# Two attention layers with routed feed-forwards: projections and loads two steps ahead, and the position table added by VectorE in all five score units

### Which function is being tuned?

```python
xn = _layernorm(x)
x = x + _L0_attn_ref(xn, ...) + _L0_ffn_ref(xn, ...)
xn = _layernorm(x)
x = x + _L1_attn_ref(xn, ...) + _L1_ffn_ref(xn, ...)

# L0 attention: causal; scores are clipped to -10..10 before the mask
scores = clip(einsum('bhtd,bhsd->bhts', q, k) * SCALE, -10, 10) + mask
out = einsum('bhts,bhsd->bhtd', softmax(scores), v);  out @ Wout.T
# L0 feed-forward: top 1 of 8 experts, at most 512 tokens for an expert (the rest get 0)
# L1 attention: 38 offsets back from each token, a bias by head and offset, a gate
scores = q . k[n - off] * scale + pos_bias[off, h];  alpha = softmax(scores)
(alpha . v) * sigmoid(x @ Wgate.T + bgate) @ Wout.T + bout
# L1 feed-forward: top 2 of 8 experts (128 -> 512 -> 128, gelu) plus a shared expert
```

### Which lines change?

Before the loops, step 1 (and the first layer's step 2 up to the normalised tokens) is now prepared too; inside them, step s + 2 is projected, spread and loaded while step s is scored (`xnT` gets two buffers, and the load goes to the end of the step's queue). The normalised tokens are written straight into their store `XN`, without a copy by DMA. The position tables are built in DRAM in step 1, loaded in step 2 and split by GpSimd in steps 4 and 5 (before: ahead of step 1's spread, and in steps 1 and 3). The second slot table's fill is gone, since dropped tokens now read row 0 with a gate of zero, and the other fill is divided between the layers. In the second layer VectorE adds the table in all five units, so that the identity products of units 2 and 4 fall away.

```diff
-ADDED = (0, 1, 3)
+ADDED = (0, 1, 2, 3, 4)
-    y_slots0 = nc.dram_tensor("y_slots0", (2 * B * T, D), F32, kind="Internal").ap()
+    y_slots0 = nc.dram_tensor("y_slots0", (B * T, D), F32, kind="Internal").ap()
-        xnT = sb("xnT", [P, SC])
+        xnT = [sb(f"xnT{u}", [P, SC]) for u in range(2)]
+        def normal_tile(step, t):
+            return XN[:, step % NS * ST + t, :]
...
 # SyncE, first layer
-            keep(0)
             spread(0)
             load(0)
             sp.dma_start(X[:, 2 * ST:NT, :], x_tiles[:, 2 * ST:NT, :]).then_inc(x_rest, 16)
-            sp.wait_ge(lines_done, 1)
-            for a in range(2):
-                sp.dma_start(scr_line ..., tables ...).then_inc(lines_in, 16)
-            sp.wait_ge(lines_in, 32)
-            load_table(query_table, 1, query_table_in)
-            load_table(key_table, 0, key_table_in)
+            spread(1)
+            load(1)
...
             def body(s, first, last):
-                if s + 1 < NS:
-                    keep(s + 1)
-                    spread(s + 1)
-                    load(s + 1)
-                    fill_slots(s + 1)
+                if s + 2 < NS:
+                    spread(s + 2)
+                fill_slots(s * CAP, CAP)
+                if s == 1:
+                    sp.wait_ge(lines_done, 1)
+                    for a in range(2):
+                        sp.dma_start(scr_line ..., tables ...).then_inc(lines_in, 16)
+                if s == 2:
+                    sp.wait_ge(lines_in, 32)
+                    load_table(query_table, 1, query_table_in)
+                    load_table(key_table, 0, key_table_in)
+                if s + 2 < NS:
+                    load(s + 2)
...
 # SyncE, second layer
             def body1(s, first, last):
                 n = 2 * s
-                if not last:
-                    keep(s + 1)
-                    spread(s + 1)
-                    load(s + 1)
+                if s + 2 < 2 * NS:
+                    spread(s + 2)
                 load_maxima(n + 1 - B)
+                rows = (BLOCKS * SLOTS - B * T) // NS
+                fill_slots(B * T + (s - NS) * rows, rows)
                 if not last:
                     load_maxima(n + 2 - B)
+                if s + 2 < 2 * NS:
+                    load(s + 2)
...
 # GpSimd
-                if s in (1, 3):
-                    split_tables(s // 2)
+                if s in (4, 5):
+                    split_tables(s - 4)
...
 # VectorE, before the first layer's loop
             normalise(1)
+            split(1)
+            dve.wait_ge(x_rest, 32)
+            moments_of(2)
+            normalise(2)
...
 # VectorE, first layer's step
-                if not last:
-                    split(s + 1)
+                if s + 2 < NS:
+                    split(s + 2)
...
 # TensorE, first layer's step (ScalarE likewise)
-                if not last:
-                    project(s + 1)
+                if s + 2 < NS:
+                    project(s + 2)
...
 # TensorE, second layer's step (ScalarE likewise)
-                    project(s + 1)
+                if s + 2 < 2 * NS:
+                    project(s + 2)
+                else:
+                    pe.wait_ge(negT_done, m + 1)
```

More of the change, by code:

```diff
@@ L312, in spread @@
                 if layer[0]:
-                    sp.dma_start(scr_x[at], xnT[:]).then_inc(xnT_kept, 16)
+                    sp.dma_start(scr_x[at], xnT[step % 2][:]).then_inc(xnT_kept, 16)
                 sp.wait_ge(scratch_in, 192 * (step + 1))
[L316 to L320, removed]
             def load(step):
@@ L350, in _, with fill_slots @@
             sp.dma_start(X[:, 2 * ST:NT, :], x_tiles[:, 2 * ST:NT, :]).then_inc(x_rest, 16)
-            sp.wait_ge(lines_done, 1)
-            for a in range(2):
[L353 to L356, removed]
-            sp.wait_ge(lines_in, 32)
-            load_table(query_table, 1, query_table_in)
-            load_table(key_table, 0, key_table_in)
[L361 to L365, removed]
+            spread(1)
+            load(1)
+            def fill_slots(first, rows):
+                sp.dma_start(x_slots[first:first + rows, :].rearrange("(a p) d -> p a d", p=P),
+                             spread_over(ones_sq, [[P, P], [0, rows // P], [1, D]])).then_inc(spare_in, 16)
             sp.wait_ge(consts, 5)
-            fill_slots(0)
             for h2 in range(2):
@@ L405, in _ @@
                              x0_all[:, i * quarter:(i + 1) * quarter].rearrange("p (a d) -> p a d", d=D)).then_inc(y0_stored, 16)
-            keep(NS)
             spread(NS)
             load(NS)
+            spread(NS + 1)
+            load(NS + 1)
             load_maxima(0)
@@ L656, in normalise @@
                 dve.wait_ge(newt, 4 * step + 4)
-                if step:
-                    dve.wait_ge(xn_kept, 16 * step)
-                    dve.wait_ge(xn_turned, step)
                 for t in range(ST):
-                    last = dve.tensor_scalar(xn[:, t, :], tokens(step, t),
+                    last = dve.tensor_scalar(normal_tile(step, t), tokens(step, t),
                                              moments[:, t, 0:1], rstd[:, t:t + 1], ALU.subtract, ALU.mult)
@@ L949, in _ @@
             normalise(NS + 1)
+            split(NS + 1)
             for i in range(UNITS):
@@ L952, in _ @@
             negate(0)
+            stream(2)
+            moments_of(NS + 2)
+            normalise(NS + 2)
             def choose():
@@ L1025, in body1 @@
                     add_bias(n + u, 1)
-                    if u == 0 and not last:
-                        split(s + 1)
+                    if u == 0 and s + 2 < 2 * NS:
+                        split(s + 2)
                     if last and u == 0:
@@ L1031, in body1 @@
                         finish(1 - u, n + u - 1)
-                    if u and s + 2 < 2 * NS:
-                        stream(s + 2 - NS)
-                        moments_of(s + 2)
+                    if u and s + 3 < 2 * NS:
+                        stream(s + 3 - NS)
+                        moments_of(s + 3)
                     if ranks:
@@ L1037, in body1 @@
                     add_bias(n + u, 2)
-                    if u and s + 2 < 2 * NS:
-                        normalise(s + 2)
+                    if u and s + 3 < 2 * NS:
+                        normalise(s + 3)
                     if ranks:
@@ L1152, in _, with turn @@
                            wT0[:, 2, :].rearrange("p (n a d) -> p a n d", a=2, n=PAIRS), ACT.Copy).then_inc(wt_done, 1)
-            def turn(step, first):
+            def turn(step):
                 act.wait_ge(xn_turned, step + 1)
[L1156 to L1160, removed]
+                if step >= 2:
+                    act.wait_ge(v_ps, 2 * (step - 1))
+                if step >= NS + 2:
+                    act.wait_ge(xnT_kept, 16 * (step - NS - 1))
+                act.activation(xnT[step % 2][:], psA[:], ACT.Copy).then_inc(xnT_done, 1)
             def project(step, first):
@@ L1203, in _ @@
             layer = [0]
-            turn(0, True)
+            turn(0)
             project(0, True)
             values_out(0)
+            turn(1)
+            project(1, False)
             act.wait_ge(wt1_ps, 1)
@@ L1232, in body @@
                 exps(n, 2)
-                if not last:
-                    turn(s + 1, False)
+                if s + 2 < NS:
+                    turn(s + 2)
                 exps(n, 3)
-                if not last:
-                    project(s + 1, False)
+                if s + 2 < NS:
+                    project(s + 2, False)
                 exps(n, 4)
@@ L1290, in exps1 @@
                     act.activation(probs[i].rearrange("p (a c) -> p a c", a=2), psS[1][:], ACT.Exp).then_inc(exp_done, 1)
-            turn(NS, False)
+            turn(NS)
             project(NS, False)
@@ L1295, in _ @@
             values_out(NS)
+            turn(NS + 1)
+            project(NS + 1, False)
             maxima_out(0)
@@ L1364, in turn @@
                 for t in range(ST):
-                    last = pe.transpose(psA[:, t * P:(t + 1) * P], xn[:, t, :], ident[:])
+                    last = pe.transpose(psA[:, t * P:(t + 1) * P], normal_tile(step, t), ident[:])
                 last.then_inc(xn_turned, 1)
@@ L1370, in project, with value_product @@
                 w = wT1 if layer[0] else wT0
-                pe.matmul(psA[:], w[:, 0, :], xnT[:], start=True, stop=True).then_inc(q_ps, 1)
-                pe.matmul(psB[:], w[:, 1, :], xnT[:], start=True, stop=True).then_inc(k_ps, 1)
-            def value_product(u, ps, wv, biased_too):
+                pe.matmul(psA[:], w[:, 0, :], xnT[step % 2][:], start=True, stop=True).then_inc(q_ps, 1)
+                pe.matmul(psB[:], w[:, 1, :], xnT[step % 2][:], start=True, stop=True).then_inc(k_ps, 1)
+            def value_product(step, u, ps, wv, biased_too):
                 for h2 in range(2):
@@ L1387, in value_product @@
                     at = u * T + t * P
```

(37 more changed lines are left out.)

67 lines of the change are left out of this document (36 added, 31 removed).

### What does the profiler show before the change?

One profiled execution on the slowest core, in us unless ns is written; L12 is line 12 of the kernel. 1 busy time (PEld: TensorE's weight loads), 2 busy tenths in 40 slices (PEclk: granted clock), 3 DMA queues, 4 the chain that ended last, 5 costly groups with the idle time before them and its releaser, 6 DMA issues.

```text
span 1269.6 us, 26687 instructions
## 1 busy us (share of the span) xinstructions
PE 870.1 (69%) x10898; PEld 646.8 (51%) x10898; DVE 584.4 (46%) x1287; ACT 332.7 (26%) x555; POOL 288.5 (23%) x278
## 2 busy tenths in 40 slices
PE   3514676776604467798788888798572299999990
PEld 2413554555404246565656565566451178888650
DVE  5413768667703243656464646554751022222242
ACT  2302333344201112222222222222120033333330
POOL 4100316111462200202020202000077400000575
PEclk8756878788856668888978897988887599999995
DMA  4985566665124504141423132323011266666332
GB/s 123 148 171 129 119 139 138 138 138 130 39 73 116 130 26 94 37 92 47 82 59 70 49 80 65 64 64 56 2 62 51 76 186 185 192 188 184 91 101 76
DMA packets 129907, 127.30 MB, mean 100 GB/s; under 512 B 12611, under 2 KB 113424, under 8 KB 126736
## 3 DMA queue, kind: packets, MB, share of 16 engines
q1 hardware_dynamic: 123664, 113.26, 37.6%
q0 software_dynamic: 6144, 12.60, 3.5%
HBM read 68.28 MB, written 52.94 MB: 95 GB/s over the span
## 4 chain that ended last, share of the span: by engine, by line
PE 27%; DMA 23%; SPq 16%; POOL 13%; DVE 12%; issue 9%; ACT 1%; POOLq 0%; DVEq 0%; ACTq 0%
DMA ks<-scr_k 12%; SPq L306 8%; PE psN L1454 7%; POOL x_slots L602 5%; POOL tables L623 5%; PE psS L1631 5%; DMA tables<-in_L_ffn_w 4%; PE psS L1624 3%; PE psN L1790 3%; DMA scr_k<-k_parts 3%; POOL x_slots L555 3%; PE psS L1417 3%; DMA scr_line<-tables 2%; SPq L329 2%; DVE wide_all L889 2%
## 5 line engine op out<-in xcount | busy, mean ns | idle before, releaser
L896 DVE TENSOR_REDUCE granules<-psS 128x16 f32<-128x1024 f32 x80 | 97.9, 1224 | 217.7 <-PE psS L1631 184.1
L1417 PE MATMUL psS<-qs,ks 48*64 48x256 bf16 (+7 forms) x2048 | 113.6, 251 | 110.5 <-DMA ks<-scr_k 97.0
L1417 PEld LDWEIGHTS psS<-qs,ks 48*64 48x64 bf16 (+1 forms) x2048 | 91.6, 116 | 139.8 <-DMA ks<-scr_k 84.4
L686 DVE SCALAR_TENSOR_TENSOR wide_all<-wide_all,cap 128x1024 f32<-128x1024 f32 x80 | 107.4, 1359 | 101.1 <-ACT wide_all L1200 100.8
L1454 PE MATMUL psN<-wide_all,vals 128*32 128x192 f32 (+3 forms) x2048 | 135.8, 342 | 8.7 <-DVE wide_all L686 8.7
L1200 ACT ACTIVATE wide_all<-psS 128x1024 f32<-128x1024 f32 x80 | 81.5, 1024 | 187.8 <-PE psS L1417 187.8
L1454 PE MATMUL psN<-wide_all,ones_pad 128*32 128x192 f32 (+3 forms) x2048 | 127.0, 331 | 0.0
L1624 PE MATMUL psS<-ks,qs 48*64 48x128 bf16 (+3 forms) x1024 | 61.9, 267 | 89.4 <-DVE granules L896 46.5
L1286 ACT ACTIVATE wide_all<-wide_all 128x1024 f32<-128x1024 f32 x48 | 50.7, 1057 | 269.1 <-DVE wide_all L889 269.1
L1624 PEld LDWEIGHTS psS<-ks,qs 48*64 48x64 bf16 x1024 | 49.8, 125 | 115.3 <-DVE granules L896 51.0
L623 POOL DMA_INDIRECT tables<-y_slots,slots_at x64 | 61.1, 955 | 200.6 <-DMA y_slots<-tables 181.4
(11 more groups left out here) (253 smaller groups left out, 1252.1 us busy)
## 6 DMA issues: line engine op xcount, KB each, us to landing
tables<-in_L_ffn_w SPq DMA_DIRECT2D x80, 256.0 KB, 3.1
qs<-scr_q SPq DMA_DIRECT2D x32, 384.0 KB, 5.7
ks<-scr_k SPq DMA_DIRECT2D x32, 384.0 KB, 9.2
scr_q<-q_parts SPq DMA_DIRECT2D x32, 192.0 KB, 2.8
scr_k<-k_parts SPq DMA_DIRECT2D x32, 192.0 KB, 2.8
x_slots<-ones_sq SPq DMA_DIRECT2D x8, 640.0 KB, 12.0
tables<-x_slots SPq DMA_DIRECT2D x40, 128.0 KB, 2.2
y_slots<-tables SPq DMA_DIRECT2D x40, 128.0 KB, 3.0
```

Of the source, the lines that this page charges most:

```text
L686: dve.scalar_tensor_tensor(out=to, in0=to, scalar=CLIP_LO, in1=top, op0=ALU.max, op1=ALU.min).then_inc(clipped, 1)
L896: dve.tensor_reduce(out=granules[:, 16 * i:16 * (i + 1)], in_=psS[0][:].rearrange("p a (g c) -> p (a g) c", c=BLK), axis=AX.X, op=ALU.max) ...
L1417: last = pe.matmul(ps[r:r + BLK, w, at:at + width], kb[r:r + rows, p, t0 + BLK * b:t0 + BLK * (b + 1)], qb[r:r + rows, p, t0 + BLK * b:t0 ...
```

### How fast was the old version?

| | before |
|---|---|
| time, median of 3 runs | 1268.34 us (1267.52 to 1269.44) |
| profiled execution, time / span | 1271.36 us / 1269.6 us |
| TensorE busy (matmul) | 870.1 us, 69% |
| VectorE busy | 584.4 us, 46% |
| ScalarE busy | 332.7 us, 26% |
| GpSimd busy | 288.5 us, 23% |
| chain that ended last, by engine | PE 27%, DMA 23%, SyncE's queue 16%, POOL 13%, DVE 12%, issue 9% |
| chain, costliest line | reads of `ks` from DRAM, 12% |

### What was expected?

Both attention layers were taken as bounded by a chain (projection, split, spread, load, next scores), not a full engine. Gains of 33 + 38 + 25 + 27 = 123 us gave about 1145 us, range 1115 to 1180 us.

### Did it help?

Change in run time: -9.1%.

The changed kernel takes 1154.72 us, the median of four runs (1150.11 to 1155.66), against 1268.89 us of the kernel before on the same chip: a ratio of 0.9087, 95% interval 0.9054 to 0.9121. The forecast was 1145 us, with a range of 1115 to 1180. A run over 1.5% above the fastest of its kernel counts as slow and is left out of comparisons; only the last experiment has such runs.

The account below looks back on a forecast made before the run.

Parts of the forecast that it names:

- The waits for the loads would go: Both attention layers: TensorE's waits for `ks` (37.3 us before step 1, 45.8 first layer, 20.9 second) go with earlier spread.
- The waits were priced at their length: Attention layers: gains of about 33 of 37.3 us, 38 of 45.8 us, and 25 us in the second layer.
- 26 was thought possible: First layer: a 33.1 us step holds 25.4 us of TensorE and 22.1 us of VectorE work, so near 26 us.
- the second layer's waits: Second layer: about 25 us regained, its first boundary included; six steps there waited 20.9 us for `ks`.
- The start: Before step 1: about 33 us gained of the 37.3 us wait, some returning as VectorE waits for the remaining tokens.
- The first layer's other steps: Six later steps of the first layer: about 38 of 45.8 us gained, table split and tighter queues costing some.
- The adds: Second layer, units 2 and 4 moved to VectorE: about 1.7 of 3.35 us for each of 16 sequences, 27 us.
- The experts and the scatters between the layers keep their time.: Stages outside the attention loops: no change in time expected, 0 us.
- Slower, by VectorE as the new limit: Every step waits for VectorE, 43 us of adds on the path, only 30 us gained: about 1281 us; slower 0.04.

Follow-up runs that it names:

- the last experiment: The faster version (1121.9 us) with the tables' writes in four row pieces behind the loads of steps 2 to 5: 1096.5 and 1100.6 us; two slow runs, 1120.2 and 1120.3.

### Why was the prediction right, and where its terms were off?

The forecast was 1145 us and 1154.7 us was measured, 0.9087 of the kernel before. The main cause of the gain of 114 us is that the reads of `ks` and `qs` now land before a step needs them: with the loads alone put one step later, and everything else of the change kept, the kernel took 1241.1 us, 86.4 more, and TensorE waited 95.9 us for `ks` (4.9 with the change, 139.9 before).

- **The waits for the loads would go.** Right: within the loops none is left. It was the queue place and not the smaller fills: with all the fills of before in the first layer the kernel took 1145.2 us, and that layer was as quick as in the changed kernel (slots known at 260.4 and 259.6 us). What the normalised tokens' direct way into their store is worth by itself was not tried.
- **The waits were priced at their length.** This term was too small: TensorE also works more slowly behind a wait. The twelve products behind one took 1.06 us at a granted clock of 0.50, and 0.63 us at 1.00 without it. With the identity products kept, so that TensorE's work is that of before, a step of the second layer went from 63.9 to 56.3 us: 2.9 us of that is the same TensorE work done in 48.9 instead of 51.8 us, at a granted clock of 0.91 instead of 0.84. In the first layer a step could fall from 33.1 us (clock 0.80 to 0.81) to 22.7 us (clock 1.00), where 26 was thought possible. For the second layer's waits the prediction allowed 25 us; up to its slots, that layer went from 478.0 to 429.8 us, 48.2 less: 26.6 us of waits and 20.3 us of faster products. The change with only the loads put back late loses the same 48.2 us there.
- **The start, 33 us forecast, 42.1 measured.** The first sequence's division came 8.3 us later, as the prediction had it (VectorE waits for the remaining tokens first). But before, TensorE lost not only the wait of 37.3 us in that stretch: 9.0 us without a releaser lay in it too, beside the tables' writes. These three make 38.0 of the 42.1 us. Of the gain, 11.5 us go again when only the loads are late; most of the rest is the tables' move, since the stage took 29.9 us longer with the tables put back ahead of the loop.
- **The first layer's other steps, 38 us forecast, 29.3 measured.** The prediction gave "some" of the gain to the table split and tighter queues; they cost more. Steps 2 and 3, beside the tables' transfers, took 39.6 and 28.9 us, where steps with the tables written ahead of the loop took 22.7 to 23.2 us: 23 us. Two steps in which GpSimd splits the tables took 29.1 and 28.5 us, against 22.7 and 23.5 us in a version with the splits moved out of them: 11 us. This is why moving the tables out of the start is worth so little in the changed kernel: with them put back there, it took 1161.1 us, 6.4 more.
- **The adds, 27 us forecast.** They were over-priced: with the identity products put back the kernel took 1174.3 us, 19.5 more, of which 14.0 lie in the second layer. The prediction let half of TensorE's saving turn into waits for VectorE, without a reason; of the 53.6 us that it counted (16 times 3.35) about a quarter was kept. In that stage TensorE's busy time fell by 38.9 us, at a granted clock of 0.85 instead of 0.89, and its waits for VectorE grew from 61.3 to 85.4 us. And the adds are worth little of their own: alone in the kernel before they gave 1265.4 against 1270.1 us, for the waits for `ks` in the second layer grew from 42.9 to 64.6 us.
- **"The experts and the scatters between the layers keep their time."** This held for the stage between the layers (0.3 us less) and for the second layer's experts and sums (1.0 more), but the wait between the second layer's slots and its scatter was put at nothing, and there the step failed. The second layer's fill is issued behind the load of the maxima, so the last one is issued at 798.9 us and lands at about 801.6 us, while the slots are known at 785.0 us. The scatter waits for it: 17.6 us instead of 1.0. With the fill issued first the gap was 1.0 us again and the kernel took 1142.9 us, 11.8 less. The loss is the change's own, and it is where the gain of the second layer went from 62.2 to 45.6 us.

So the total was near the forecast since errors cancelled: the loads gave more, and the tables, the splits and the fill took more than was allowed for. The mechanism was right; that the sum came within 10 us was in part luck. Slower, by VectorE as the new limit, did not come. In an undisturbed step of the first layer VectorE is busy for 21.95 of 22.7 us and TensorE for 21.25, so both are nearly full. VectorE alone does not set the pace there: a step with 19.76 us of VectorE work, in the run without the key table's split, still took 22.7 us. In the steps with the splits it does come near: 27.61 of 28.5 us.

### What carries over to other kernels?

Price a wait at the bottleneck engine by a step without it, where the trace has one, and not by the wait's length: the work beside it may run at a lower clock too. When a transfer is moved out of a stretch where everybody waits, look at what it will meet in its new place, and whether another engine's next step waits for it in the queue's order; a fill that could have gone first cost 16.6 us because it stood behind something that came late. What one gain is worth can depend on another: the five adds gave 4.8 us alone and 19.5 us with the early loads, the tables' move 21.5 us alone and 6.4 us with them. Try each alone and both together.

### What did the runs show of the hardware?

**A wait slows what follows it.** The same 12 products at the same place of a step, in the kernel before behind a wait for `ks`, and in the changed kernel with the identity products put back, without one (start, length, idle before):

```profile
681.96 1.06 PE L1624 MATMUL psS<-ks,qs 48*64 48x256 bf16 x12 [4.66 <-DMA ks<-scr_k]
```

```profile
599.00 0.63 PE L1642 MATMUL psS<-ks,qs 48*64 48x256 bf16 x12
```

The windows of just these products (span, busy time and count of PE, PEld, DVE, ACT and POOL, granted clock, DMA share, GB/s) show a granted clock of 0.50 behind the wait and of 1.00 without it.

```profile
681.96:683.02 1.06, 1.06 (x13) 0.93 (x14) 0.00 (x0) 0.00 (x0) 0.00 (x0) 0.50 0.00 0
```

```profile
599.00:599.63 0.63, 0.63 (x14) 0.59 (x14) 0.00 (x0) 0.53 (x1) 0.00 (x0) 1.00 0.00 0
```

A granted clock of 1.00 is the upper level of 2.4 GHz all the time, and 0.50 the lower one, 1.2 GHz; the 0.80 to 0.84 of the kernel before are a mixture, and the engine had stood idle for `ks` in each of those steps. In the second layer up to its slots this made 20.3 us for the same products, beside 26.6 us of waits.

**Writes with few heads outermost.** A DMA with 4 heads in its outermost dimension ran at 21 to 27 GB/s, one with 16 at 94 to 98 GB/s, and the busy share of the DMA engines was about 0.2 against 0.8, so a quarter of the bytes took as long as the whole; cut the other way, with 16 heads in each piece, the kernel took 1143.5 instead of 1183.9 us. The Trainium skill has the rule on the page "DMA: Bandwidth & Descriptors", section "Rules for kernel authors": an outermost dimension of fewer than 16 keeps the DMA to at most that many engines. The traces agree.

**Stalls with no releaser.** TensorE stopped in the middle of groups of equal products while the tables' transfers held the DMA engines (busy share 0.84 and 0.99 in the two steps). From the changed kernel's timeline of TensorE (start, length, idle before):

```profile
107.79 0.49 PE L1472 MATMUL psN<-wide_all,vals 128*32 128x192 f32 x4
113.06 0.53 PE L1472 MATMUL psN<-wide_all,vals 128*32 128x192 f32 x2 [4.77 <-issue]
```

They were 15.3 us in the first layer, 0.9 with the tables ahead of the loop, 3.3 with the writes in pieces of 4 heads, 7.4 in pieces of 16 rows, and 11.1 in step 6 when the writes were moved there. That they follow the transfers is shown; what TensorE lacks in them is not. The profile lists an instruction queue (q8, 74 packets, 1.21 MB) that shares the DMA engines, and the Trainium skill's page "Runtime: NRT & Kernel Launch", section "Terms", says that an engine's instruction memory is refilled in blocks of 16 KiB. 1.21 MB in 74 packets is 16.4 KB each, which agrees; that the stalls are late refills remains an inference.

**Most of the second layer's full steps have one of two lengths.** With nearly the same waits for VectorE (10.2 and 12.1 us in two steps of the changed kernel), a step took 52.2 us at a clock of 0.90 or 58.2 to 58.8 us at 0.77 to 0.82 (TensorE busy for 42.0 or 46.1 to 49.0 us, VectorE for 39.5 in both). Each long step adds 6 us to a run, which may explain much of a spread like 1127 to 1143 us; only one run of each kernel has a trace, so this is not shown. What decides the length was not found.

**Shared time of GpSimd and VectorE.** VectorE's clips took 1.22 us each in undisturbed steps, and 1.81 us on average in the stretch of the two table splits (175 to 240 us). With the splits taken out of that stretch, and the tables' transfers moved behind the first layer's loads, they took 1.22 us there too (second line; operation, count, busy us and mean ns, idle before):

```profile
L690 DVE SCALAR_TENSOR_TENSOR wide_all<-wide_all,cap 128x1024 f32<-128x1024 f32 x24 | 42.7, 1808 | 3.2 <-ACT wide_all L1212 3.1
```

```profile
L680 DVE SCALAR_TENSOR_TENSOR wide_all<-wide_all,cap 128x1024 f32<-128x1024 f32 x22 | 26.5, 1222 | 17.6 <-ACT wide_all L1202 17.5
```
